# x, bias and the decay product put together in the output by DMAs, two of them accumulating, instead of by GpSimd additions

## The chip, the cores and the metric

The kernel runs on one core of one Trainium2 chip. The metric is the device time of one execution in microseconds (us). PE is TensorE (PEld its weight loads), DVE is VectorE, ACT is ScalarE, POOL is GpSimd and SP is SyncE. All times inside an execution are counted from the start of the profiled span.

## The reference

All of it is float32. x has 2048 rows (2 x 1024) of 512 numbers.

```
xn   = layernorm(x)
W    = Wr + Wc                       # 512 x 512, upper triangular, from weight and decay_value
base = x + xn @ W + bias             # the "attention" part with its residual
probs = softmax(xn @ gate_w)         # 8 experts; top 2 kept, their weights normalized
moe(t) = sum over the 2 experts e of weight * (silu(xn w1[e]) * (xn w3[e])) @ w2[e]
out  = base + moe
```

w1 and w3 are 512 x 1792 for each expert and w2 is 1792 x 512.

## The kernel before, in words

The rows are worked in 16 tiles of 128 (NT = 16), in NG = 4 groups of G = 4. The program of each engine is written out by hand, and semaphores alone order the engines. It has a head, in which normalization, routing and the base are made, and a loop over superblocks of up to 640 sorted rows of one expert, in which PE runs the three matrix products in a split form (high and low parts).

**Loads.** SP loads x in eight DMAs of 512 KB into `xs` (L393), with the small inputs between them, among them one broadcast row of bias, `bias_row` (L398). As each tile is normalized, SP stores it to the DRAM tensor `xn_rows` (L404), from which rows are gathered later. The four `xn` buffers are reused by the next group, so DVE waits for these stores (L727) before it normalizes the next group's tiles.

**Normalization.** DVE makes statistics (L706, L709), ACT the square root (L563), DVE the normalized tile (L728). PE transposes it (L943), ACT copies the transpose into `xnT` (L558), and PE multiplies with the gate (L973) and turns the logits (L961).

**Routing.** DVE alone computes softmax, top 2, ranks, the table of superblocks and the slot of each row (L766 to L876). PE adds two prefix products once the choice is known (L995, L996), and 32 small products, in four parts, turn the slots into a table of row numbers (L1001); DVE makes `ids` of it (L895). POOL then copies five columns (L498) and issues five indirect gathers of 256 KB (L504). PE transposes the gathered rows (L943) and the superblock loop starts (L1039).

**The base.** PE fills its time in the routing with 16 decay products (L983), three ahead of the prefix products, nine between these and the table's, three behind the table's, and the last behind the transposes. ACT copies each from PSUM to one of four buffers `decay_out` (L592), which lie in the weight buffer `raw[2]`. POOL first adds bias to each tile of `xs` in place (L474, 16 instructions, as the normalized tiles come), then the decay product (L481, 16), and stores each group of four tiles to `out`, 1 MB a group (L484). The last of these groups comes behind the gathers in POOL's order. Later the superblocks add their rows to `out` by accumulating indirect DMAs (L542).

**The weights.** SP loads the weights in chunks of three 512 KB DMAs (L412, L414). The first two chunks are loaded as soon as the table of superblocks is there; the third goes to `raw[2]`, so SP first waits (L422) until all 16 tiles of the base are added. ACT makes the high part of a chunk (L607, L613) and waits for the chunk to be loaded. ACT's order in the head is: twelve decay copies, chunk 0, wait for the table, the first part of chunk 1, three decay copies, five copies of gathered rows, the last decay copy, and then the superblocks. Before these it waits for the first three stores of the base (L636), and in their second step for the last (L647), since `silu`, `g` and `gT` lie over `xs`.

Of the kernel before, what the change touches and what calls it, by code (L numbers as in the profile page):

```python
# [26 lines left out]
F32 = mybir.dt.float32  # L27
# [3 lines left out]
ALU = mybir.AluOpType  # L31
ACT = mybir.ActivationFunctionType
AX_X = mybir.AxisListType.X
ds = bass.ds

P = 128
# [22 lines left out]
def decay_moe_kernel(nc, x, weight, bias, decay_value, gate_w, w1, w2, w3, out):  # L59
    B, S, D = x.shape  # L60
    T = B * S
    E, _, M = w1.shape
    NT = T // P
# [9 lines left out]
    G = 4  # L73
    NG = NT // G
# [3 lines left out]
    W13 = DC * 2 * MC  # L78
    W2E = MP * D
# [11 lines left out]
    USED_CREDIT = 1 + max(-w2_used(n - W2_DIST[n % NCH]) for n in range(1, NCH + 1))  # L91
    DECAY_CREDIT = 2
    XN_CREDIT = 16
    BASE_CREDIT = 4
    G_CREDIT = 2
    SILU_CREDIT = 1
    Y_CREDIT = 1
# [3 lines left out]
    out_tiles = out[0:T, :].rearrange("(g q p) d -> g p q d", p=P, q=G)  # L101
# [4 lines left out]
    with ctx:  # L106
# [30 lines left out]
        o = w2_at[1]  # L137
        power = [place(f"power{k}", [P, D], F32, o + 4 * D * k) for k in range(2)]
        w1_row = place("w1_row", [P, D], F32, o + 8 * D)
        bias_row = place("bias_row", [P, D], F32, o + 12 * D)  # L140
        decay = place("decay", [P, DC, D], F32, o + 16 * D)
        zeros = place("zeros", [P, D], F32, o + (16 + 4 * DC) * D)
        diagonal = place("diagonal", [P, D], F32, o + (20 + 4 * DC) * D)
# [4 lines left out]
        xs = place("xs", [P, NT, D], F32)  # L148
        o = x_at
# [25 lines left out]

        xnT = place("xnT", [P, NT, DC, P], F32, w13_at[2])
        assert NT * D <= 4 * W13

        decay_out = [place(f"decay_out{q}", [P, D], F32, raw_at[2] + 4 * D * q) for q in range(G)]
        assert G * D <= W13 + W2E  # L180

        pick_lane = place("pick_lane", [P, NKT, P], F32, w13_at[1])
        assert NKT * P <= 2 * W13
# [5 lines left out]
        scrap = place("scrap", [P, 16], F32)  # L189
# [52 lines left out]
        w1_loaded = sem("w1_loaded")  # L242
        w0_loaded = sem("w0_loaded")
        gate_loaded = sem("gate_loaded")
        bias_loaded = sem("bias_loaded")
        consts_ready = sem("consts_ready")
        dve_step = sem("dve_step")
        decay_ready = sem("decay_ready")
# [2 lines left out]
        xn_ready = sem("xn_ready")  # L251
# [5 lines left out]
        logits_full = sem("logits_full")  # L257
        decay_full = sem("decay_full")
        decay_out_ready = sem("decay_out_ready")
        bias_added = sem("bias_added")  # L260
        base_ready = sem("base_ready")
        base_stored = sem("base_stored")
        last_base_stored = sem("last_base_stored")
        spare_stored = sem("spare_stored")
# [36 lines left out]
        def expert_of(eng, s):  # L301
            return eng.value_load(tab[0:1, EXPERT_ROW, ds(s, 1)], min_val=0, max_val=E - 1)
# [74 lines left out]
        def decay_bank(t):  # L377


            return decay_ps[t % 2] if t < NT - G else out_ps[1 + t % 2]  # L380
# [7 lines left out]
        @block.sync  # L388
        def _(sp):

            sp.dma_start(dv[:, :], decay_value.rearrange("k a -> a k").to_broadcast([P, 2])).then_inc(dv_loaded, 16)
            for n in range(2 * NG):
                sp.dma_start(xs[:, n * G // 2:(n + 1) * G // 2, :], x_tiles[n]).then_inc(x_loaded[n], 16)  # L393
                if n == 1:
                    sp.dma_start(w1_row[:, :], weight[1:2, :].to_broadcast([P, D])).then_inc(w1_loaded, 16)
                    sp.dma_start(w0_col[:, :], weight[0, :].rearrange("(k p) -> p k", p=P)).then_inc(w0_loaded, 16)
                    sp.dma_start(gate[:, :, :], gate_w.rearrange("(k p) e -> p k e", p=P)).then_inc(gate_loaded, 16)
                    sp.dma_start(bias_row[:, :], bias.rearrange("(a d) -> a d", a=1).to_broadcast([P, D]))\  # L398
                        .then_inc(bias_loaded, 16)

            with sp.Fori(0, NG) as i:
                for q in range(G):
                    sp.wait_ge(xn_ready, i * G + q + 1)
                    sp.dma_start(xn_tiles[ds(i * G + q, 1)].rearrange("a p d -> (a p) d"),  # L404
                                 xn[q][:, :]).then_inc(xn_stored[q], 16)
            sp.wait_ge(tab_ready, 1)

            def load_chunk(expert, c, buf):
                w13_dst = raw[buf][:, 0:W13].rearrange("p (k h m) -> p k h m", k=DC, h=2)
                for h, w in enumerate((w1, w3)):  # L410
                    src = w[ds(expert, 1), :, c * MC:(c + 1) * MC].rearrange("a (k p) m -> (a p) k m", p=P)
                    sp.dma_start(w13_dst[:, :, h, :], src).then_inc(raw_loaded[buf], 16)  # L412
                src = w2[ds(expert, 1), c * MC:(c + 1) * MC, :].rearrange("a (k p) d -> (a p) k d", p=P)
                sp.dma_start(raw[buf][:, W13:W13 + W2E].rearrange("p (k d) -> p k d", k=MP), src)\  # L414
                    .then_inc(raw_loaded[buf], 16)

            expert = expert_of(sp, 0)
            for n in range(2):
                load_chunk(expert, n, RAW_BUF[n])

            sp.wait_ge(base_ready, NT + BASE_CREDIT)
            with sp.Fori(0, NS) as s:  # L422
                with sp.If(size_of(sp, s) > 0):
# [12 lines left out]
        def _(pool):  # L436
# [26 lines left out]
            pool.memset(scrap[:, 5:6], 0.0).then_inc(base_ready, BASE_CREDIT)  # L463

            pool.dma_start(xn_dram[T:T + P, :], zeros[:, :]).then_inc(spare_stored, 16)
            pool.dma_start(out[T:T + P, :], zeros[:, :]).then_inc(spare_stored, 16)

            pool.wait_ge(bias_loaded, 16)
            with pool.Fori(0, NG) as i:
                for q in range(G):  # L470

                    pool.wait_ge(xn_ready, i * G + q + 1)
                    xt = xs[:, ds(i * G + q, 1), :].rearrange("p a d -> p (a d)")
                    pool.tensor_tensor(xt, xt, bias_row[:, :], ALU.add).then_inc(bias_added, 1)  # L474
            pool.wait_ge(bias_added, NT)

            def base_group(i, *stored):
                for q in range(G):
                    pool.wait_ge(decay_out_ready, i * G + (q + 1 + DECAY_CREDIT))
                    xt = xs[:, ds(i * G + q, 1), :].rearrange("p a d -> p (a d)")  # L480
                    pool.tensor_tensor(xt, xt, decay_out[q][:, :], ALU.add).then_inc(base_ready, 1)  # L481

                pool.wait_ge(base_ready, i * G + (G + BASE_CREDIT))
                pool.dma_start(out_tiles[ds(i, 1)].rearrange("a p q d -> (a p) q d"),  # L484
                               xs[:, ds(i * G, G), :]).then_inc(*stored)

            with pool.Fori(0, NG - 1) as i:
                base_group(i, base_stored, 16)

            def lo2(c, s, n):  # L490

# [22 lines left out]
            for q in range(G):  # L514
                pool.wait_ge(xn_stored[q], 16 * NG + XN_CREDIT)
            gather(0)
            base_group(NG - 1, last_base_stored, 16)
            lo2(0, 0, 0)
            with pool.Fori(0, NS) as s:
                size = size_of(pool, s)  # L520
# [31 lines left out]
        def _(act):  # L552
# [16 lines left out]
            for n in range(NG):  # L569
                for t in range(n * G, (n + 1) * G):  # L570
                    turned_out(t)
                if n + 1 < NG:
                    root(n + 1)
                else:

                    act.wait_ge(base_ready, 1)
# [7 lines left out]
            act.wait_ge(y_ready, Y_CREDIT)  # L584
            act.activation(scrap[:, 4:5], scrap[:, 3:4], ACT.Silu)

            def decayed_out(i, q, bank):

                act.wait_ge(decay_full, i * G + q + 1)

                act.wait_ge(base_ready, i * G + (q + 1 - G + BASE_CREDIT))
                act.activation(decay_out[q][:, :], bank[:, :], ACT.Copy).then_inc(decay_out_ready, 1)  # L592

            with act.Fori(0, NG - 1) as i:
                for q in range(G):
                    decayed_out(i, q, decay_bank(q))

            def hi13(s, n, h):

# [26 lines left out]
            act.wait_ge(table_full, 1)  # L626
            for h in range(2):
                hi13(0, 1, h)
            for q in range(G - 1):
                decayed_out(NG - 1, q, decay_bank(NT - G + q))  # L630
            for n in range(TPS):
                turn_hi(0, n, 0)
            decayed_out(NG - 1, G - 1, decay_bank(NT - 1))


            act.wait_ge(base_stored, 16 * (NG - 1))  # L636
# [496 lines left out]
```

## Time and profile before

| what | us |
|---|---|
| median of 3 runs | 1139.93 (1139.77 to 1140.85) |
| the profiled execution, its own time | 1138.5 |
| span of its profile | 1136.9 |
| PE busy in the span | 1088.5 |
| POOL busy in the span | 311.2 |
| start of the superblock loop on PE | 107.5 |

The span is the profiled execution from its first to its last instruction; 1.6 us of that execution's time lie outside it. The profiled execution was 1.4 us shorter than the median of the runs. A busy PE is a PE with matmuls in its pipeline. The share of a DMA window is that of the core's 16 DMA engines, which all queues share.

### The profile page before, as it was taken

How to read it: one execution, taken by the hardware profiler on the slowest of the kernel's cores; microseconds unless marked ns; L12 is line 12 of the kernel's file. 1: busy time of each engine (PE TensorE's matmuls, PEld its weight loads, DVE VectorE, ACT ScalarE, POOL GpSimd, SP SyncE). 2: the span in 40 equal slices, each digit the busy share in tenths (PEclk: the TensorE clock that was granted, in tenths of full speed). 3: DMA queues.
4: the chain of work that ended last, by engine and by line, in shares of the span. 5: the costliest groups of instructions: out<-in, count | busy, mean ns of one | idle time of the engine just before them, and what ended most of it. 6: DMA issues, size and time to landing. Idle time of an engine off the chain costs nothing.

```text
span 1136.9 us, 16754 instructions
## 1 busy us (share of the span) xinstructions
PE 1088.5 (96%) x6032; PEld 929.2 (82%) x6033; DVE 425.9 (37%) x671; ACT 399.8 (35%) x638; POOL 311.2 (27%) x214
## 2 busy tenths in 40 slices
PE   5888999999999999899999999999999999999993
PEld 2466999988888888799898989899998888888882
DVE  7994433334233333242323432333233323333331
ACT  2423333344234333342324332343333433343332
POOL 5555211033113311322103311133101331133103
PEclk9998999999999999999999999999999999999997
DMA  7162623354216411722335403354114523353313
GB/s 259 74 222 78 198 78 112 112 103 157 89 57 168 157 53 60 191 67 103 112 99 108 141 21 111 111 101 157 47 64 157 112 102 111 111 117 132 111 55 42
DMA packets 93074, 126.78 MB, mean 112 GB/s; under 512 B 5792, under 2 KB 65184, under 8 KB 93024
## 3 DMA queue, kind: packets, MB, share of 16 engines
q1 hardware_dynamic: 82992, 100.17, 26.4%
q0 software_dynamic: 10032, 25.96, 10.6%
q8 instruction: 29, 0.48, 0.2%
q14 instruction: 21, 0.17, 0.0%
HBM read 107.76 MB, written 18.35 MB: 111 GB/s over the span
## 4 chain that ended last, share of the span: by engine, by line
PE 91%; DVE 3%; issue 2%; DMA 1%; POOL 1%; ACT 0%; POOLq 0%; SPq 0%; DVEq 0%; ACTq 0%
PE up_ps L1039 57%; PE out_ps L1058 30%; PE up_ps L943 2%; PE out_ps L983 1%; DVE xn L728 1%; PE up_ps L983 1%; DMA xn_rows<-xn 1%; DVE stats L706 1%; DMA xs<-in_L_attn_x_dram 0%; DMA x_rows<-xn_rows,gather_ids 0%; PE out_ps L973 0%; POOL x_rows L504 0%; POOL out_dram L542 0%; POOLq L299 0%; POOL xs L481 0%
## 5 line engine op out<-in xcount | busy, mean ns | idle before, releaser
L1039 PE MATMUL up_ps<-xT_hi,w_hi 128*128 128x272 f32 (+1 forms) x1344 | 433.2, 322 | 3.0 <-issue 3.0
L1039 PE MATMUL up_ps<-xT_lo,w_hi 128*128 128x272 f32 (+1 forms) x1344 | 433.3, 322 | 0.0
L1039 PE MATMUL up_ps<-xT_hi,w_lo 128*128 128x272 f32 (+1 forms) x1344 | 433.3, 322 | 0.0
L493 POOL TENSOR_TENSOR w_lo<-w_raw,w_hi 128x1024 fp32r<-128x1024 f32 x57 | 151.9, 2665 | 680.6 <-ACT w_hi L613 680.6
L920 DVE TENSOR_TENSOR g<-up_ps,silu 128x272 f32<-128x272 f32 (+1 forms) x168 | 88.1, 525 | 512.6 <-PE up_ps L1039 512.6
L1039 PEld LDWEIGHTS up_ps<-xT_hi,w_hi 128*128 128x128 f32 x1344 | 253.2, 188 | 21.7 <-issue 3.3
L1039 PEld LDWEIGHTS up_ps<-xT_lo,w_hi 128*128 128x128 f32 x1344 | 253.1, 188 | 18.4
L1039 PEld LDWEIGHTS up_ps<-xT_hi,w_lo 128*128 128x128 f32 x1344 | 253.2, 188 | 17.4
L654 ACT ACTIVATE gT_hi<-g 128x272 fp32r<-128x272 f32 (+1 forms) x168 | 83.8, 499 | 340.1 <-DVE g L920 340.1
L1058 PE MATMUL out_ps<-w_hi,gT_hi 128*128 128x512 f32 (+1 forms) x504 | 198.0, 393 | 0.0
L1058 PE MATMUL out_ps<-w_hi,gT_lo 128*128 128x512 f32 (+1 forms) x504 | 196.9, 391 | 0.0
L1058 PE MATMUL out_ps<-w_lo,gT_hi 128*128 128x512 f32 (+1 forms) x504 | 196.8, 390 | 0.0
L650 ACT ACTIVATE silu<-up_ps 128x272 f32<-128x272 f32 (+1 forms) x168 | 77.7, 463 | 260.5 <-PE up_ps L1039 260.5
L883 DVE TENSOR_TENSOR w_lo<-w_raw,w_hi 128x1024 fp32r<-128x1024 f32 x116 | 136.9, 1222 | 21.4 <-ACT w_hi L607 21.4
L927 DVE TENSOR_TENSOR gT_lo<-g,gT_hi 128x272 fp32r<-128x272 f32 (+1 forms) x168 | 94.7, 564 | 94.8 <-ACT gT_hi L654 94.8
L607 ACT ACTIVATE w_hi<-w_raw 128x1024 fp32r<-128x1024 f32 x116 | 115.7, 1044 | 10.5 <-PE out_ps L1001 10.5
L1058 PEld LDWEIGHTS out_ps<-w_hi,gT_lo 128*128 128x128 f32 (+1 forms) x504 | 90.2, 179 | 24.8
L1058 PEld LDWEIGHTS out_ps<-w_hi,gT_hi 128*128 128x128 f32 (+1 forms) x504 | 90.2, 179 | 23.2
L1058 PEld LDWEIGHTS out_ps<-w_lo,gT_hi 128*128 128x128 f32 (+1 forms) x504 | 90.2, 179 | 21.2
L542 POOL DMA_INDIRECT out_dram<-x_rows,scatter_ids x36 | 56.6, 1573 | 64.7 <-ACT x_rows L668 57.4
L613 ACT ACTIVATE w_hi<-w_raw 128x1024 fp32r<-128x1024 f32 x57 | 59.5, 1044 | 0.0
L504 POOL DMA_INDIRECT x_rows<-xn_rows,gather_ids x45 | 44.8, 995 | 18.5 <-issue 11.0
(135 smaller groups left out, 416.6 us busy)
## 6 DMA issues: line engine op xcount, KB each, us to landing
w_raw<-in_L_ffn_w_dram SPq DMA_DIRECT2D x174, 512.0 KB, 5.5
xs<-in_L_attn_x_dram SPq DMA_DIRECT2D x8, 512.0 KB, 8.5
xn_rows<-xn SPq DMA_DIRECT2D x16, 256.0 KB, 2.1
out_dram<-xs POOLq DMA_DIRECT2D x4, 1024.0 KB, 6.2
x_rows<-xn_rows,gather_ids POOLq DMA_INDIRECT x45, 5.7
out_dram<-x_rows,scatter_ids POOLq DMA_INDIRECT x36, 5.5
w_row<-in_L_attn_weight_dram SPq DMA_DIRECT2D x1, 256.0 KB, 5.5
bias_row<-in_L_attn_bias_dram SPq DMA_DIRECT2D x1, 256.0 KB, 5.5
```

The costliest lines, as they stand in the source:

```text
L493: pool.tensor_tensor(w2_lo[W2_BUF[c]][:, :], raw[RAW_BUF[c]][:, W13:W13 + W2E], w2_hi[W2_BUF[c]][:, :].bitcast(F32), ALU.subtract).then_in ...
L504: pool.indirect_dma_start(xg[j][:, :], None, xn_dram, bass.IndirectOffsetOnAxis(ap=gather_ids[:, j:j + 1], axis=0))\
L542: pool.indirect_dma_start(out, bass.IndirectOffsetOnAxis(ap=scatter_ids[:, j:j + 1], axis=0), y[j][:, :], None, compute_op=ALU.add).then_i ...
L607: act.activation(w13_hi[W13_BUF[c]][:, part], raw[b][:, part], ACT.Copy).then_inc(hi13_done, 1)
L613: act.activation(w2_hi[W2_BUF[c]][:, :], raw[RAW_BUF[c]][:, W13:W13 + W2E], ACT.Copy)\
L650: act.activation(silu[u % 2][:, 0:n], up_bank(2 * u)[:, 0:n], ACT.Silu)\
L654: act.activation(gT_hi[step % 2][:, mb, first:first + n], g[u % 2][:, 0:n], ACT.Copy)\
L883: ins = dve.tensor_tensor(w13_lo[W13_BUF[c]][:, part], raw[RAW_BUF[c]][:, part], w13_hi[W13_BUF[c]][:, part].bitcast(F32), ALU.subtract)
L920: dve.tensor_tensor(g[u % 2][:, 0:n], up_bank(2 * u + 1)[:, 0:n], silu[u % 2][:, 0:n], ALU.mult).then_inc(g_ready, 1)
L927: dve.tensor_tensor(gT_lo[step % 2][:, mb, run], g[u % 2][:, 0:n], gT_hi[step % 2][:, mb, run].bitcast(F32), ALU.subtract).then_inc(gT_rea ...
L1039: last = pe.matmul(bank[:, 0:n], lhs[:, block], rhs[:, k, first:first + n], start=(i == 0), stop=(i == 3 * DC - 1))
L1058: last = pe.matmul(out_ps[j][0:rows, :], lhs[:, k, j * P:j * P + rows], rhs[:, part], start=(c == 0 and k == 0 and i == 0), stop=(c == NCH ...
```

## The change

Bias, x and the decay product no longer meet in SBUF. POOL, through its own DMA queue, writes the bias row from DRAM into all 512 rows of a group of `out` (1 MB, DRAM to DRAM), when both loads of x of that group have landed. When that has landed, it issues a second DMA that adds the group's `xs` to `out`, and when that has landed too and ACT has copied the four decay products of the group over `xs`, a third that adds those. So there are 12 DMAs of 1 MB in place of 4, eight of them accumulating, and the 32 additions of POOL are gone. The buffers `decay_out` and `bias_row`, and the load of the latter, are gone as well; ACT's copy of a decay product waits for the group's x to have been added instead of for a free buffer; SP no longer waits before the third chunk of weights. A small wait of ACT (L576) uses another semaphore.

```
-                    sp.dma_start(bias_row[:, :], bias.rearrange("(a d) -> a d", a=1).to_broadcast([P, D]))\
-                        .then_inc(bias_loaded, 16)
...
-            sp.wait_ge(base_ready, NT + BASE_CREDIT)
...
-            pool.wait_ge(bias_loaded, 16)
-            with pool.Fori(0, NG) as i:
-                for q in range(G):
-
-                    pool.wait_ge(xn_ready, i * G + q + 1)
-                    xt = xs[:, ds(i * G + q, 1), :].rearrange("p a d -> p (a d)")
-                    pool.tensor_tensor(xt, xt, bias_row[:, :], ALU.add).then_inc(bias_added, 1)
-            pool.wait_ge(bias_added, NT)
-
-            def base_group(i, *stored):
-                for q in range(G):
-                    pool.wait_ge(decay_out_ready, i * G + (q + 1 + DECAY_CREDIT))
-                    xt = xs[:, ds(i * G + q, 1), :].rearrange("p a d -> p (a d)")
-                    pool.tensor_tensor(xt, xt, decay_out[q][:, :], ALU.add).then_inc(base_ready, 1)
-
-                pool.wait_ge(base_ready, i * G + (G + BASE_CREDIT))
-                pool.dma_start(out_tiles[ds(i, 1)].rearrange("a p q d -> (a p) q d"),
-                               xs[:, ds(i * G, G), :]).then_inc(*stored)
-
-            with pool.Fori(0, NG - 1) as i:
-                base_group(i, base_stored, 16)
+            for n in range(NG):
+                pool.wait_ge(x_loaded[2 * n], 16)
+                pool.wait_ge(x_loaded[2 * n + 1], 16)
+                pool.dma_start(out[n * G * P:(n + 1) * G * P, :],
+                               bias.rearrange("(a d) -> a d", a=1).to_broadcast([G * P, D])).then_inc(bias_stored[n], 16)
+            for n in range(NG):
+                pool.wait_ge(bias_stored[n], 16)
+                pool.dma_start(out_tiles[n], xs[:, n * G:(n + 1) * G, :], accum_op=ALU.add).then_inc(x_added[n], 16)
+
+            def add_decayed(n, *added_to_base):
+                pool.wait_ge(x_added[n], 16)
+                pool.wait_ge(decay_out_ready, (n + 1) * G + DECAY_CREDIT)
+                pool.dma_start(out_tiles[n], xs[:, n * G:(n + 1) * G, :], accum_op=ALU.add).then_inc(*added_to_base)
+
+            for n in range(NG - 1):
+                add_decayed(n, base_stored, 16)
...
             gather(0)
-            base_group(NG - 1, last_base_stored, 16)
+            add_decayed(NG - 1, last_base_stored, 16)
...
-            def decayed_out(i, q, bank):
-
-                act.wait_ge(decay_full, i * G + q + 1)
-
-                act.wait_ge(base_ready, i * G + (q + 1 - G + BASE_CREDIT))
-                act.activation(decay_out[q][:, :], bank[:, :], ACT.Copy).then_inc(decay_out_ready, 1)
+            def decayed_out(t, bank):
+
+                act.wait_ge(decay_full, t + 1)
+                act.wait_ge(x_added[t // G], 16)
+                act.activation(xs[:, t, :], bank[:, :], ACT.Copy).then_inc(decay_out_ready, 1)
```

## Rows read from the trace of the kernel before

**Rows 1.** The chain that ended last, in order of time: start, length, what.

```profile
12.06 7.18 DMA xn_rows<-xn
...
54.07 0.49 PE out_ps L995 x2
...
54.78 3.43 PE out_ps L983 x8
...
73.73 2.17 PE out_ps L983 x8
...
97.90 3.68 DMA x_rows<-xn_rows,gather_ids
...
107.50 24.17 PE up_ps L1039 x192
```

**Rows 2.** DVE in order of time: start, busy, line, operation.

```profile
19.36 3.95 DVE L728 TENSOR_SCALAR xn<-xs,mv,rstd 128x512 f32<-128x512 f32 x4 [0.34 <-DMA xn_rows<-xn]
...
48.37 1.33 DVE L778 TENSOR_TENSOR route<-rev,route_v 128x128 f32<-128x128 f32 x1
...
77.34 2.30 DVE L871 TENSOR_TENSOR pick_lane<-lane_iota,lane_f 128x1024 f32<-128x1024 f32 x1
...
84.86 1.21 DVE L871 TENSOR_TENSOR pick_lane<-lane_iota,lane_f 128x1024 f32<-128x1024 f32 x1
```

**Rows 3.** Line L728 alone: least, median and longest of one, in ns.

```profile
L728 DVE TENSOR_SCALAR xn<-xs,mv,rstd x16: 539/938/1492, 11.3 to 37.5; 128x512 f32<-128x512 f32 x16
```

**Rows 4.** POOL in order of time.

```profile
12.10 5.41 POOL L474 TENSOR_TENSOR xs<-xs,bias_row 128x512 f32 x4 [6.64 <-DVE xn L728]
...
48.29 1.26 POOL L481 TENSOR_TENSOR xs<-xs,decay_out 128x512 f32 x1 [6.47 <-ACT decay_out L592]
...
79.23 0.77 POOL L484 DMA_DIRECT2D out_dram<-xs  x1 [0.68 <-POOL xs L481]
91.02 1.11 POOL L498 COPY gather_ids<-ids 128x5 uint32<-128x5 uint32 x1 [11.03 <-DVE ids L895]
```

**Rows 5.** Windows: stretch, its length, busy times, granted clock, DMA share, GB/s.

```profile
1.00:20.00 19.00, 6.99 (x20) 3.50 (x21) 13.80 (x41) 4.44 (x8) 9.74 (x22) 1.00 0.91 327
20.00:44.00 24.00, 21.05 (x89) 8.34 (x87) 22.47 (x41) 10.37 (x19) 16.91 (x12) 1.00 0.36 136
9.00:20.00 11.00, 6.99 (x20) 3.50 (x21) 9.94 (x24) 2.69 (x5) 5.41 (x4) 1.00 1.04 397
44.00:61.00 17.00, 14.03 (x50) 8.89 (x50) 14.82 (x50) 4.84 (x9) 5.14 (x4) 0.90 0.00 0
243.00:255.00 12.00, 12.00 (x55) 9.93 (x54) 2.30 (x4) 2.99 (x6) 6.27 (x5) 1.00 0.87 110
244.70:245.20 0.50, 0.50 (x4) 0.39 (x3) 0.00 (x0) 0.04 (x1) 0.21 (x1) 1.00 1.00 184
```

**Rows 6.** DMA queues from 67 to 86 us: packets, MB, share of 16 engines.

```profile
q1 hardware_dynamic: 2656, 3.15, 50.8%
```

**Rows 7.** Waits of SP's own queue up to 110 us: total, times, longest.

```profile
SPq L422 <- POOL xs L481: 37.9, 1, 37.9
```

**Rows 8.** ACT in order of time.

```profile
47.53 0.58 ACT L592 ACTIVATE decay_out<-up_ps 128x512 f32<-128x512 f32 x1
...
89.86 2.00 ACT L607 ACTIVATE w_hi<-w_raw 128x1024 fp32r<-128x1024 f32 x2 [10.50 <-PE out_ps L1001]
...
120.52 2.00 ACT L607 ACTIVATE w_hi<-w_raw 128x1024 fp32r<-128x1024 f32 x2
```

**Rows 9.** DMA issues of the whole span: KB each, median us to landing.

```profile
xn_rows<-xn SPq DMA_DIRECT2D x16, 256.0 KB, 2.1
```

**Rows 10.** PE in order of time, the last part of the table.

```profile
87.51 2.31 PE L1001 MATMUL out_ps<-pick_tile,pick_lane 128*128 128x150 f32 x16 [0.90 <-DVE pick_tile L876]
```

**Rows 11.** DMA queues from 75 to 79 us (q0 POOL's, q1 SP's).

```profile
q0 software_dynamic: 266, 1.04, 63.9%
q1 hardware_dynamic: 504, 0.54, 38.0%
```

More of the change, by code:

```diff
@@ L93, in decay_moe_kernel @@
     XN_CREDIT = 16
-    BASE_CREDIT = 4
     G_CREDIT = 2
@@ L139, in decay_moe_kernel @@
         w1_row = place("w1_row", [P, D], F32, o + 8 * D)
-        bias_row = place("bias_row", [P, D], F32, o + 12 * D)
         decay = place("decay", [P, DC, D], F32, o + 16 * D)
@@ L177, in decay_moe_kernel @@
         assert NT * D <= 4 * W13
-        decay_out = [place(f"decay_out{q}", [P, D], F32, raw_at[2] + 4 * D * q) for q in range(G)]
-        assert G * D <= W13 + W2E
         pick_lane = place("pick_lane", [P, NKT, P], F32, w13_at[1])
@@ L244, in decay_moe_kernel @@
         gate_loaded = sem("gate_loaded")
-        bias_loaded = sem("bias_loaded")
         consts_ready = sem("consts_ready")
@@ L259, in decay_moe_kernel @@
         decay_out_ready = sem("decay_out_ready")
-        bias_added = sem("bias_added")
-        base_ready = sem("base_ready")
+        bias_stored = [sem(f"bias_stored{n}") for n in range(NG)]
+        x_added = [sem(f"x_added{n}") for n in range(NG)]
         base_stored = sem("base_stored")
@@ L462, in _ @@
             pool.memset(scrap[:, 2:4], 0.0).then_inc(y_ready, Y_CREDIT)
-            pool.memset(scrap[:, 5:6], 0.0).then_inc(base_ready, BASE_CREDIT)
+            pool.memset(scrap[:, 5:6], 0.0).then_inc(consts_ready, 1)
             pool.dma_start(xn_dram[T:T + P, :], zeros[:, :]).then_inc(spare_stored, 16)
             pool.dma_start(out[T:T + P, :], zeros[:, :]).then_inc(spare_stored, 16)
-            pool.wait_ge(bias_loaded, 16)
-            with pool.Fori(0, NG) as i:
-                for q in range(G):
-                    pool.wait_ge(xn_ready, i * G + q + 1)
-                    xt = xs[:, ds(i * G + q, 1), :].rearrange("p a d -> p (a d)")
-                    pool.tensor_tensor(xt, xt, bias_row[:, :], ALU.add).then_inc(bias_added, 1)
-            pool.wait_ge(bias_added, NT)
-            def base_group(i, *stored):
-                for q in range(G):
-                    pool.wait_ge(decay_out_ready, i * G + (q + 1 + DECAY_CREDIT))
-                    xt = xs[:, ds(i * G + q, 1), :].rearrange("p a d -> p (a d)")
-                    pool.tensor_tensor(xt, xt, decay_out[q][:, :], ALU.add).then_inc(base_ready, 1)
-                pool.wait_ge(base_ready, i * G + (G + BASE_CREDIT))
-                pool.dma_start(out_tiles[ds(i, 1)].rearrange("a p q d -> (a p) q d"),
-                               xs[:, ds(i * G, G), :]).then_inc(*stored)
-            with pool.Fori(0, NG - 1) as i:
-                base_group(i, base_stored, 16)
+            for n in range(NG):
[12 more added lines that the diff above has]
+                add_decayed(n, base_stored, 16)
             def lo2(c, s, n):
@@ L574, in _ @@
                 else:
-                    act.wait_ge(base_ready, 1)
+                    act.wait_ge(consts_ready, 13)
                     act.activation(scrap[:, 6:7], scrap[:, 5:6], ACT.Exp)
@@ L585, in _ @@
             act.activation(scrap[:, 4:5], scrap[:, 3:4], ACT.Silu)
-            def decayed_out(i, q, bank):
-                act.wait_ge(decay_full, i * G + q + 1)
-                act.wait_ge(base_ready, i * G + (q + 1 - G + BASE_CREDIT))
-                act.activation(decay_out[q][:, :], bank[:, :], ACT.Copy).then_inc(decay_out_ready, 1)
-            with act.Fori(0, NG - 1) as i:
-                for q in range(G):
-                    decayed_out(i, q, decay_bank(q))
+            def decayed_out(t, bank):
+                act.wait_ge(decay_full, t + 1)
+                act.wait_ge(x_added[t // G], 16)
+                act.activation(xs[:, t, :], bank[:, :], ACT.Copy).then_inc(decay_out_ready, 1)
+            for t in range(NT - G):
+                decayed_out(t, decay_bank(t))
             def hi13(s, n, h):
@@ L628, in _ @@
                 hi13(0, 1, h)
-            for q in range(G - 1):
-                decayed_out(NG - 1, q, decay_bank(NT - G + q))
+            for t in range(NT - G, NT - 1):
+                decayed_out(t, decay_bank(t))
             for n in range(TPS):
                 turn_hi(0, n, 0)
-            decayed_out(NG - 1, G - 1, decay_bank(NT - 1))
+            decayed_out(NT - 1, decay_bank(NT - 1))
             act.wait_ge(base_stored, 16 * (NG - 1))
```

## The prediction

> **What bounds the kernel now.** I read the chain of waits first, in order of time. From 107.50 us on it is PE alone: the loop's 192 first products follow each other without a gap for 24.17 us, and the rest of the span goes on like that [rows 1]. The loop keeps its work, so the change can only move the start of the loop: what it is worth is read before 107.5 us. There the chain has four parts. The first normalized row tile waits 7.18 us to be stored, until 19.24; then DVE works until the logits are there; the prefix products come at 54.07 and the nine decay products behind them run from 54.78 to 75.90; the last gather lands at 101.58, 5.92 us before the loop [rows 1].
>
> Next I read DVE and POOL in order of time, side by side, because DVE's instructions of one line have two lengths. The 128x1024 comparison takes 2.30 us at 77.34 and 1.21 us at 84.86 [rows 2]; the normalization takes 539 ns at best and 938 in the middle [rows 3]. The long ones lie under POOL's additions: the 128x128 comparison at 48.37 ends at 49.70, just behind POOL's addition from 48.29 to 49.55, and the long normalizations run beside the bias additions, 5.41 us for four [rows 2, 4]. So POOL's additions hold DVE up. Last I read the windows for the DMA engines: full from 9 to 20 us (share 1.04 at 397 GB/s), 0.36 from 20 to 44, empty from 44 to 61 [rows 5].
>
> **The change: what it frees.** Twelve of the DVE instructions in the routing are stretched, one for each decay addition up to 78 us, the first at 48.37 and the last at 77.34 [rows 2]. Against their unstretched neighbours the twelve lose 11.9 us: 3.1 in the three before the choice, 7.7 in the eight between the prefix products and the first part of the table, 1.1 in the last. All of it goes. A group of four normalizations takes 3.95 us [rows 2] where 4 x 0.55 = 2.2 would do [rows 3]: about 1.65 us in each of four groups go as well. POOL itself loses 32 additions of 1.3 to 1.5 us and gains eight DMA issues at 0.77 us [rows 4]; POOL is not what ends last, so this counts for nothing, its cover being the 11 us that it idles before the ids [rows 4]. ACT's twelve copies keep their length.
>
> **What it adds: DMA time.** All queues share the 16 engines, so I count the time for which all 16 are busy, from the first packet (about 2.9 us) up to the last gathered row.
> - Front traffic: 0.91 x 19 = 17.3 us, less the bias row that is no longer loaded (0.26 MB at 397 GB/s, 0.7): 16.6 [rows 5].
> - The other row stores: 0.36 x 24 = 8.6 [rows 5].
> - Four bias copies of 1.05 MB. No DRAM to DRAM copy is in this trace. Below: at the 397 GB/s of the loads, 2.6 us each; above: at an accumulate's 184 GB/s, 5.7 [rows 5]. I take 2.6, since a copy reads once and writes once as a load does: 10.6.
> - Accumulates into DRAM: the loop's scatters are the nearest row. At their best they run 184 GB/s with the engines full: 5.7 us for 1.05 MB. Over five of them, 1.31 MB take 0.87 x 12 = 10.4 us, so 8.4 for 1.05 MB, starts included [rows 5]. A scatter starts anew every 256 KB; here 1 MB goes in one piece and mostly queues behind another, so I take 6.0. Four of x: 24.0. Three of decay products ahead of the gather: 18.0.
> - Chunks of weights: two took 0.508 x 19 = 9.65 us [rows 6], so three take 14.5. The third now follows at once, since SP's wait of 37.9 us for the base [rows 7] is gone. It is first used at 120.52 [rows 8], so loading it early gains nothing.
> - The five gathers: 1.31 MB, 3.3 us.
>
> The sum is 95.6 us. The third chunk is last in SP's queue, and I let half of it (2.4) fall behind the gathers: 93.2. The queues are almost never empty (x is still being added when the first decay group is ready), so this ends at 2.9 + 93.2 = 96.1, and the last row lands 1.4 us later: a row store of 256 KB takes 2.1 [rows 9], of which 0.7 is transfer. That is 97.5 against 101.58: **4.1 us earlier**.
>
> **Does the compute side allow that?** The front first. The first row store waits behind the loads of x [rows 1], and two bias copies and part of a third now come between, 2.1 to 2.6 MB at 397 GB/s: 5.3 to 6.6 us, I take 5.7. DVE waits for that store before it normalizes the second group (at 19.36 [rows 2]), so the second group ends 5.7 us late. Groups three and four win back 1.65 each, 3.3; beside the accumulates of x their row stores come later, for which I give back 1.3. So the logits are 3.7 us late. The choice then comes at 54.07 + 3.7 - 3.1 = 54.7, but PE is in its third decay product until 51.8 + 3.7 = 55.5: prefix products at 55.5, 1.4 late. Nine decay products at 2.17 [rows 1] end at 54.78 + 1.4 + 19.5 = 75.7; the first of them took 3.43 because PE had stood still and its clock had dropped, and it no longer stands still. DVE's first part of the table is ready at 76.7 + 1.4 - 7.7 = 70.4, ahead of PE, and the others keep ahead. So the table is four times 2.31 [rows 10] behind 75.7: 84.9, against 89.82, 4.9 earlier. The gathers are issued 4.9 earlier, behind the accumulates in POOL's queue, and the DMA sum above, with its 4.1, comes last.
>
> **New waits.** ACT's copy of a decay product waits for x to be added. The first is wanted at 47.53 [rows 8]; its accumulate ends near 2.9 + 16.6 + 10.6 + 6 and some row stores, about 39. The cover is 8 us; behind ACT stand PE's third decay product and the prefix products, so without cover each us late is a us lost. The later three have more cover. POOL's third decay accumulate waits for tile 11 (near 76.3), and the gather behind it for ids at 86: 9 us of cover. The last one holds POOL's first low part until about 106, which PE wants at 131 [rows 1]; ACT's waits for the base, ahead of the loop and in its second step, are passed by then. ACT's first part of chunk 1 now stands at 89.86 [rows 8] and waits for that load: a rival.
>
> From 75 to 79 us a base store and a weight load ran together; the store took 63.9% of the engines, the load 38.0% [rows 11]. The Trainium skill (DMA: Bandwidth & Descriptors, Queues, rings and completion order) says that each engine takes turns between its queues by packets. By that, a queue of long accumulate packets would hold a weight load to about the row's 38%, where even halves give 50%: a rival by which the gain would be 1.3 us in place of 4.1.
>
> **Forecast.** Span 1136.9 - 4.1 = 1132.8, own time of the execution 1134.4. The profiled run of before lay 1.4 us under its median, so against the median the time is 1139.9 - 4.1 = **1135.8 us**. Where accumulates cost 5.7, the queues give 6.2; where they cost 6.25, 2.35. Own range of this case 1133.7 to 1137.6.
>
> **Rivals.**
> 1. *Accumulates at the scatters' rate (slower).* Each 0.1 us on an accumulate is 0.7 us on the gather, since seven stand ahead of it in POOL's queue. At 6.6 us the gain is gone, above 6.9 the kernel is slower by more than 0.2%; at 8.4 it is 7 x 2.4 - 4.1 = 12.7 slower, 1152.6. For it: the mean over five scatters [rows 5]. Against it: their full-speed window, and the small pieces. Its likeliest place is half-way, 7.5 us: 6.4 slower, 1146.3.
> 2. *Chunk 1 late (no change).* Chunks 0 and 1 can be issued at about 66. At 38.0% of the engines [rows 11] their 9.65 us take 25.4, until 91.4, and 92.8 with landing; ACT's 2.00 us put the copies of the last decay products at 95, PE's transposes behind them at 98, and the loop at 106.2: 1.3 us gained, 1138.6. At half of the engines they land at 86.7 and cost nothing.
> 3. *Bias copies at 5.7 us.* 12.4 us more of DMA, most of it in the front, where it delays the logits by 8 to 10 us more, and the queue by up to 12: 1144 to 1148. For it: both sides are in DRAM. Against: the broadcast rows of the front come at the full rate [rows 5].
> 4. *The front is not delayed.* If row stores pass the bias copies, the table comes 8.6 earlier, but the DMA sum stays: 4.1, or 6.2 with cheap accumulates, 1133.7.
>
> **Chances.** Forecast with rival 4: 0.48. Rival 2, and small errors that cancel: 0.20. Rival 1: 0.22, and rival 3: 0.10. Two kernels of this length can be told apart by about 0.2%, 2.3 us; so faster 0.48, same 0.20, slower 0.32. The range reaches from 1133.3, a little under rival 4's time, to 1147.5, past the middle of rivals 1 and 3; beyond it are 0.05 below and 0.13 above.
>
> **What would show it.** In the trace after: no DVE instruction of the routing over its short length; L728 at 0.55; the first row store landing near 25 us; the prefix products at 55 to 56; the nine products without a gap; the table at about 85; the DMA engines at a share near 1 from 3 to 96 us; the last gather at 97 to 98; the loop at about 103.4 and from there the same length. Wrong would make it: 1 MB accumulates longer than 6.9 us of full engines, ACT waiting for x or for chunk 1, a DRAM copy far from 397 GB/s, or queues that stand empty between the accumulates.

## The result and the profile after

| what | before | after |
|---|---|---|
| median beside each other, us | 1139.85 (6 runs) | 1161.24 (6 runs, 1160.04 to 1161.76) |
| span of the profile, us | 1136.9 | 1158.3 |
| logits of the last group on PE | 44.70 | 75.06 |
| prefix products | 54.07 | 82.15 |
| end of the table on PE | 89.82 | 110.20 |
| start of the superblock loop | 107.50 | 128.16 |
| from the loop's start to the end | 1029.4 | 1030.1 |

The changed kernel is slower: ratio 1.0188 with an interval of 1.0178 to 1.0199, so 21.4 us. The forecast was a gain of 4.1 us with a range up to 1147.5. It missed both the sign and the range.

The table says where: the loop starts 20.66 us later and then takes as long as before. The logits are 30.4 us late, and 9.7 of these are won back between the logits and the loop. The chain of waits after (start, length, what), beside [rows 1]:

```profile
16.10 32.44 DMA xn_rows<-xn
...
49.35 10.90 DMA xn_rows<-xn
...
61.06 7.68 DMA xn_rows<-xn
...
75.06 0.41 PE out_ps L946 x4
...
82.15 0.22 PE out_ps L980 x2
...
96.26 19.84 DMA w_raw<-in_L_ffn_w_dram
...
128.16 11.97 PE up_ps L1024 x95
```

The row stores on this chain are the fourth, the eighth and the twelfth; the fourth, of 256 KB, takes 32.44 us, and the two later ones, none of which stood on the chain before, add 10.90 and 7.68. The first one lands at about 40.3 us, just before DVE's second group at 40.38, where it landed at 19.24. The waits up to 130 us (total, times, longest) and DVE in order of time say the same from the side of the engines, beside [rows 2]:

```profile
DVE xn L713 <- DMA xn_rows<-xn: 35.9, 10, 21.5
POOL out_dram L463 <- DMA xs<-in_L_attn_x_dram: 28.1, 4, 10.5
ACT w_hi L592 <- DMA w_raw<-in_L_ffn_w_dram: 10.7, 1, 10.7
```

```profile
11.13 1.91 DVE L713 TENSOR_SCALAR xn<-xs,mv,rstd 128x512 f32<-128x512 f32 x4
40.38 0.55 DVE L713 TENSOR_SCALAR xn<-xs,mv,rstd 128x512 f32<-128x512 f32 x1 [21.54 <-DMA xn_rows<-xn]
...
97.40 1.22 DVE L856 TENSOR_TENSOR pick_lane<-lane_iota,lane_f 128x1024 f32<-128x1024 f32 x1
```

DVE's own work is as short as was hoped: 1.91 us for four normalizations against 3.95, 1.22 us for the comparison against 2.30 [rows 2]. But it waits 35.9 us for row stores. The windows, beside [rows 5] (stretch, length, busy times, granted clock, DMA share, GB/s):

```profile
1.00:20.00 19.00, 7.49 (x21) 3.93 (x22) 11.41 (x38) 4.32 (x8) 5.53 (x20) 1.00 0.92 235
20.00:44.00 24.00, 4.10 (x12) 1.65 (x10) 1.75 (x3) 1.19 (x2) 5.23 (x5) 0.65 1.01 216
44.00:61.00 17.00, 9.85 (x34) 4.07 (x33) 6.24 (x19) 4.36 (x8) 1.26 (x1) 0.69 1.06 204
```

The two last columns are the ones to read together. From 1 to 20 us the DMA engines are as busy as before (0.92 against 0.91) and move 235 GB/s in place of 327. From 20 to 61 us they are full and move 204 to 216. So something in their work takes longer for each byte; the windows don't say what. The granted clock of TensorE, as a share of the higher of its two levels (1.2 and 2.4 GHz), is 0.65 in the mean of 20 to 44 us, where PE has 4.10 us of work in 24. From 80 to 120 us, where the products are, it is 0.99, and PE is not on the chain before 69.45, so the clock doesn't explain the loss. The issues by kind (KB each, median us to landing), beside [rows 9], and the two new lines of POOL by themselves:

```profile
out_dram<-xs POOLq DMA_DIRECT2D x8, 1024.0 KB, 18.2
xs<-in_L_attn_x_dram SPq DMA_DIRECT2D x8, 512.0 KB, 14.4
out_dram<-in_L_attn_bias_dram POOLq DMA_DIRECT2D x4, 1024.0 KB, 15.2
xn_rows<-xn SPq DMA_DIRECT2D x16, 256.0 KB, 10.1
```

```profile
L463 POOL DMA_DIRECT2D out_dram<-in_L_attn_bias_dram x4: 623/635/672, 7.2 to 35.4; - x4
DMA to landing us min/median/max: 14.3/15.2/17.2
```

Everything that lies beside the bias copies is late: the loads of x (14.4 us against 8.5 before), and so the issue of the next bias copy (POOL waits 28.1 us for x), the first row stores, and the accumulates of x. The median of the row stores (10.1 against 2.1) is not the bias copies' alone, as the later ones lie beside the accumulates.

### The profile page after: what moved, and what is told of

Its sections match the earlier page's. It is cut to its first block, busy times and chain, and to the rows that moved or that the text cites. A ratio compares the mean times of both kernels' runs of the same rounds, so it can differ in the third digit from the quotient of the medians.

```text
span 1158.3 us, 16635 instructions
## 1 busy us (share of the span) xinstructions
PE 1090.4 (94%) x6032; PEld 930.7 (80%) x6033; DVE 404.5 (35%) x671; ACT 399.6 (34%) x638; POOL 277.2 (24%) x190
## 4 chain that ended last, share of the span: by engine, by line
PE 88%; DMA 7%; DVE 1%; issue 1%; SPq 1%; ACT 1%; POOLq 0%; POOL 0%; ACTq 0%; DVEq 0%
PE up_ps L1024 56%; PE out_ps L1043 30%; DMA xn_rows<-xn 4%; DMA w_raw<-in_L_ffn_w_dram 2%; PE up_ps L928 2%; PE out_ps L968 1%; DMA xs<-in_L_attn_x_dram 0%; PE up_ps L968 0%; SPq L396 0%; PE out_ps L958 0%; POOL out_dram L529 0%; DVE xn L713 0%; SPq L404 0%; POOLq L293 0%; ACT xT_hi L604 0%
## 5 line engine op out<-in xcount | busy, mean ns | idle before, releaser
L592 ACT ACTIVATE w_hi<-w_raw 128x1024 fp32r<-128x1024 f32 x116 | 115.7, 1044 | 10.7 <-DMA w_raw<-in_L_ffn_w_dram 10.7
L928 PE MATMUL up_ps<-ident,xn 128*128 128x128 f32 x64 | 12.8, 357 | 39.5 <-DVE xn L713 39.4
## 6 DMA issues: line engine op xcount, KB each, us to landing
xs<-in_L_attn_x_dram SPq DMA_DIRECT2D x8, 512.0 KB, 14.4
xn_rows<-xn SPq DMA_DIRECT2D x16, 256.0 KB, 10.1
```

Of the source, the lines that this page charges most:

```text
L592: act.activation(w13_hi[W13_BUF[c]][:, part], raw[b][:, part], ACT.Copy).then_inc(hi13_done, 1)
L928: last = pe.transpose(dst[:, k * P:(k + 1) * P], src[:, k * P:(k + 1) * P], ident[:, :])
```

## The experiments

Two explanations stood against each other. *The bias copy itself*: 1 MB copied out of one 2 KB row of DRAM holds the engines much longer than 1 MB of anything else. *The amount*: twelve DMAs of 1 MB in place of four, eight of them accumulating, are too much for the front, wherever the bias comes from.

### Each DMA by itself

A program of DMAs alone; the whole computation is left out. POOL issues one and waits for it, then the next.

> Leaves the whole computation out: only DMAs of 1 MB from POOL's queue, one after the other, each waited for; then a 1 MB load on SP's queue alone and beside four of them. Theory A (one DRAM row read 512 times is slow): the bias copy takes 10 us or more alone, the copy of 512 different DRAM rows, the store from SBUF and the store of one SBUF row 4 to 6 us each. Theory B (DRAM to DRAM is slow, whichever rows): both DRAM copies 10 us or more. Theory C (the rate is fine, turn-taking between the queues is not): both 4 to 6 us alone, and the SP load, about 4.5 us alone, takes over 10 beside any of POOL's DMAs. All: one accumulate alone 7 to 8 us, two in a row 13 to 14.

POOL in order of time; the distance from one start to the next is the time of one DMA:

```profile
6.84 0.81 POOL L51 DMA_DIRECT2D out_dram<-in_L_attn_bias_dram  x1 [6.39 <-DMA bias_row<-in_L_attn_bias_dram]
17.64 0.51 POOL L54 DMA_DIRECT2D out_dram<-in_L_attn_x_dram  x1 [10.00 <-DMA out_dram<-in_L_attn_bias_dram]
23.07 0.81 POOL L57 DMA_DIRECT2D out_dram<-xs  x1 [4.92 <-DMA out_dram<-in_L_attn_x_dram]
28.16 0.77 POOL L60 DMA_DIRECT2D out_dram<-bias_row  x1 [4.28 <-DMA out_dram<-xs]
33.19 1.32 POOL L63 DMA_DIRECT2D out_dram<-xs  x1 [4.26 <-DMA out_dram<-bias_row]
42.40 1.31 POOL L65 DMA_DIRECT2D out_dram<-xs  x1 [7.89 <-DMA out_dram<-xs]
43.17 1.84 POOL L66 DMA_DIRECT2D out_dram<-xs  x1
56.51 0.10 POOL L71 MEMSET scrap<- 128x1 f32 x1 [11.50 <-DMA out_dram<-xs]
```

The bias copy lands after 10.5 us, 512 neighbouring rows of x after 5.1, a store from SBUF after 4.8, one row of SBUF repeated 512 times after 4.7. An accumulate (L63) lands after 8.9; of two queued ones (L65, L66) the second lands 5.1 us behind the first. So the bias copy is the odd one. The single accumulate missed the expected 7 to 8 us. Theory C fell too: a 1 MB load on SP's queue lands after 5.4 us alone and after 9.6, 8.1, 5.9 and 6.1 beside the bias copy, the rows of x, the store and the accumulate, never over 10. This run left a gap: the copy of neighbouring rows moved in larger pieces, in 32 packets where the bias copy has 272. The last run below closes it.

### The bias out of SBUF, and rows of x in its place

Two kernels that keep all twelve DMAs and their order, and change the source of the bias copy alone. The first:

```
+ sp.dma_start(bias_row[:, :], ...to_broadcast([P, D])).then_inc(bias_loaded, 16)
...
- pool.dma_start(out[n * G * P:(n + 1) * G * P, :],
-                bias.rearrange("(a d) -> a d", a=1).to_broadcast([G * P, D])).then_inc(bias_stored[n], 16)
+ pool.dma_start(out_tiles[n], bias_row[:, :].unsqueeze(1).to_broadcast([P, G, D])).then_inc(bias_stored[n], 16)
```

> The changed kernel with one edit: the bias row is loaded into SBUF once, as before the change, and the four copies go from SBUF to the output. Theories A and B: the first row store lands near 25 us instead of 48.5, logits 3 to 5 us later than before the change, time 1136 to 1142 us. Theory C: POOL's queue still takes its turns, the first row store lands after 40 us, time over 1150.

The second copies the group's 512 rows of x from DRAM in place of the bias row, so it leaves the bias out and has x twice in the output:

```
-                bias.rearrange("(a d) -> a d", a=1).to_broadcast([G * P, D])).then_inc(bias_stored[n], 16)
+                xf[n * G * P:(n + 1) * G * P, :]).then_inc(bias_stored[n], 16)
```

> The changed kernel with the bias copies reading 512 different DRAM rows (rows of x) instead of one row 512 times; the output then holds twice x and no bias. Theory A: as with bias from SBUF, 1136 to 1143 us. Theory B and theory C: as the changed kernel, 1158 to 1163.

Measured: 1140.44 us (ratio to before 1.0002, 0.9992 to 1.0011) and 1140.25 (1.0001, 0.9992 to 1.0011). Both agree with each other and with the kernel before, and both are about 21 us faster than the changed kernel, with the same twelve DMAs (and in the first one load of the bias row more). So the source of the bias copies costs 20.8 us, whether it is then SBUF or other rows of DRAM: the amount doesn't explain the loss. In the trace, the kernel with the bias out of SBUF moves 6.61 MB from 9 to 25 us (413 GB/s); the changed one needs from 9 to 36 us for 6.29 MB (233 GB/s). The chain with the bias out of SBUF, and DVE's first tiles of the second group:

```profile
12.60 14.77 DMA xn_rows<-xn
...
30.12 9.96 DMA xn_rows<-xn
...
55.47 0.41 PE out_ps L950 x4
...
109.68 20.37 PE up_ps L1028 x162
```

```profile
25.39 0.55 DVE L717 TENSOR_SCALAR xn<-xs,mv,rstd 128x512 f32<-128x512 f32 x1 [8.12 <-DMA xn_rows<-xn]
27.46 1.62 DVE L717 TENSOR_SCALAR xn<-xs,mv,rstd 128x512 f32<-128x512 f32 x3 [1.52 <-DMA xn_rows<-xn]
```

The first row store lands at 25.3 us, as forecast (25); the one on the chain, until 27.4, is the second. The logits come at 55.47, where the forecast had 48.4. That is 10.8 us later than before the change, and the expectation of this run, 3 to 5, was missed. So even with a cheap bias copy the front is 7.1 us later than was forecast, and nearly all of that comes behind the first row store: DVE waits 8.1 us for that one, and 9.4 us in seven waits for later ones.

### No bias and no accumulating of x

What is left of that: the bias is left out of the output, and x is stored plainly, so of the first eight DMAs four remain.

```
- pool.dma_start(out[n * G * P:(n + 1) * G * P, :], bias...).then_inc(bias_stored[n], 16)
- for n in range(NG):
-     pool.wait_ge(bias_stored[n], 16)
-     pool.dma_start(out_tiles[n], xs[:, n * G:(n + 1) * G, :], accum_op=ALU.add).then_inc(x_added[n], 16)
+     pool.dma_start(out_tiles[n], xs[:, n * G:(n + 1) * G, :]).then_inc(x_added[n], 16)
```

> Leaves bias out: x is stored plainly from SBUF when it is loaded, and only the decay product is accumulated. It removes the bias copies and the x accumulates together. Theories A and B: the front as before the change or better (first row store before 27 us), the routing without stretched DVE instructions, 1130 to 1136 us. Theory C: still over 1145.

Measured: 1134.01 us, ratio 0.9947 (0.993 to 0.9963). DVE's first tile of the second group:

```profile
23.71 0.55 DVE L709 TENSOR_SCALAR xn<-xs,mv,rstd 128x512 f32<-128x512 f32 x1 [6.54 <-DMA xn_rows<-xn]
```

The first row store lands at 23.6 us, 1.7 earlier than with the bias out of SBUF, and from there to the logits (49.07) it takes 25.5 us and not 30.2. (Before it was 25.5 too, of which about 3.3 was to be won by shorter normalizations: 22.2.) So four bias stores and the accumulating of x, which this run takes out together, cost 6.4 us at the logits, 4.7 of them behind the first row store. With four plain stores of x still in the front, the 3.3 are not won; that these stores are the reason is likely, but not shown.

### The bias added by POOL, one accumulating DMA

POOL adds the bias to `xs` as before, and the decay product alone is left to an accumulating DMA. Nothing is left out. (The lines that go are not shown.)

```
+ for q in range(G):
+     pool.wait_ge(xn_ready, n * G + q + 1)
+     pool.tensor_tensor(xs[:, n * G + q, :], xs[:, n * G + q, :], bias_row[:, :], ALU.add).then_inc(bias_added, 1)
+ for m in {0: [], 1: [0, 1], 2: [2], 3: [3]}[n]:
+     pool.wait_ge(bias_added, (n + 1) * G)
+     pool.dma_start(out_tiles[m], xs[:, m * G:(m + 1) * G, :]).then_inc(x_added[m], 16)
```

> One half of the change undone: POOL adds bias to x in SBUF as before the change, the sum is stored plainly from SBUF (the first two groups only after the second group's additions), and only the decay product is added by an accumulating DMA. If the accumulates of x beside the row stores are what kept the version with bias from SBUF level with the kernel before: logits at 44 to 47 us (55.5 there), no stretched DVE instruction in the routing, table near 81 to 83, 1130 to 1134 us. Rival, that the decay accumulates in front of the gather and chunk 1 eat the gain: 1137 or more.

Measured: 1130.66 us, ratio 0.9925 (0.9911 to 0.994). It is 9.8 us faster than the kernel before. The logits come at 44.81, the prefix products at 51.89, the loop at 98.79. DVE's normalization is long again, as POOL's additions lie beside it:

```profile
11.29 3.83 DVE L719 TENSOR_SCALAR xn<-xs,mv,rstd 128x512 f32<-128x512 f32 x4
```

In the changed kernel this group takes 1.91 us. The Trainium skill (SBUF — State Buffer, Who interferes with whom) has VectorE, in a mode that uses two ports, and GpSimd contend for a shared pair of ports to SBUF, which the one that issues first holds for its whole instruction. The two rows, 3.83 and 1.91 us, agree with that; which ports an instruction used, no run here shows.

### Three variations

The third chunk of weights is loaded only after the gathers (SP waits for `gathered[j]` first):

> As the version with POOL's bias additions, and SP loads the third chunk of weights only when the five gathers have landed. If the third chunk's 1.5 MB in front of the gather cost time: 1 to 3 us less than that version. If chunk 1 beside the accumulates alone sets the start of the loop (the third chunk lies behind it in the same queue): no difference over 1 us.

1129.76 us, 0.9911 (0.9896 to 0.9926); the loop starts at 98.72 in place of 98.79. What holding the chunk back is worth can't be told apart from nothing.

The bias out of SBUF as above, its stores held back until the row stores of the first group have landed (`pool.wait_ge(xn_stored[q], 16 + XN_CREDIT)`), with the late third chunk:

> The version with bias from SBUF, but POOL writes the bias only when the first group's row stores have landed, and the third chunk waits for the gathers. If the queue in the front is what delays the logits: first row store at 19 to 20 us, logits at 46 to 51 instead of 55.5, 1133 to 1137 us. If the accumulates of x delay the later row stores just the same: 1139 or more.

1133.77 us, 0.9949 (0.9936 to 0.9963). The first row store lands at 19.3 us, as early as before, a later one takes 11.44, and the logits come at 49.64. All three sources can be put together by DMAs with a gain of 6.6 us, if the first row stores go ahead; that is 4.0 us less than with POOL's bias additions and the same late third chunk.

POOL's bias additions only after all four tiles of a group are normalized:

> As the version with POOL's bias additions and the late third chunk, but POOL adds bias to a group only when all four of its tiles are normalized, so that the additions lie beside the next group's statistics and not beside the normalization. If an addition of POOL holds up the normalization (0.94 against 0.48 us) but not the statistics: logits 1 to 4 us earlier and 1 to 3 us less than that version; if DVE is not what sets the front: no difference.

1131.1 us, 0.9921 (0.9907 to 0.9934), loop at 99.77: no gain. The normalization of a group is short (1.92 to 2.36 us), and the logits come at 43.69 in place of 44.75. But DVE then makes the decay matrix beside the additions (L740, 4.90 us for four), and the first decay product waits 1.64 us for it.

### ACT's order of chunk 1 and the decay copies

In all these versions chunk 1 lands about 20 us after its issue, beside the decay accumulates, and ACT stands 10.7 to 10.9 us in front of it. This version of the one with the late third chunk lets ACT first copy decay products 12 to 14:

```
+ for t in range(NT - G, NT - 1):
+     decayed_out(t, decay_bank(t))
  for h in range(2):
      hi13(0, 1, h)
- for t in range(NT - G, NT - 1):
-     decayed_out(t, decay_bank(t))
```

> The version with the bias added by POOL and the third chunk held back, and one more change: ACT copies the decay products 12 to 14 before the first part of chunk 1, not after it. Nothing of the computation is left out. Theory A (chunk 1, which lands 20 us after its issue beside the decay accumulates, holds ACT for 10.7 us, and so holds the three products behind the table and with them the transposes and the loop): the first copies of products 12 and 13 come at about 82 and 84 us and not at 88, PE no longer waits 4.2 us for them, and the loop starts 2 to 3 us earlier, near 96, 1126.5 to 1128 us. Theory B (the last gather sets the loop's start anyway, landing near 93): the loop stays within 1 us of 98.7 and the time within 1128.8 to 1130.5.

1129.16 us, 0.9904 (0.989 to 0.9918). ACT in order of time, without and with the change of order:

```profile
85.89 2.00 ACT L600 ACTIVATE w_hi<-w_raw 128x1024 fp32r<-128x1024 f32 x2 [10.71 <-DMA w_raw<-in_L_ffn_w_dram]
87.80 1.07 ACT L586 ACTIVATE xs<-out_ps 128x512 f32<-128x512 f32 x2
```

```profile
82.32 0.60 ACT L586 ACTIVATE xs<-out_ps 128x512 f32<-128x512 f32 x1 [6.96 <-issue]
84.43 0.60 ACT L586 ACTIVATE xs<-out_ps 128x512 f32<-128x512 f32 x1 [1.51 <-PE out_ps L976]
86.59 0.60 ACT L586 ACTIVATE xs<-out_ps 128x512 f32<-128x512 f32 x1 [1.56 <-PE out_ps L976]
87.08 2.00 ACT L600 ACTIVATE w_hi<-w_raw 128x1024 fp32r<-128x1024 f32 x2
```

The copies come earlier, and ACT no longer waits for the chunk. The loop starts at 97.32 in place of 98.72, between the two expectations: 1.4 us, because now the last gather (88.61 to 92.55) is next in the chain. The time lies in theory B's range: the two versions, 1129.76 and 1129.16, can't be told apart. The last decay product behind the gather takes 3.62 us in place of 2.16: from 93.4 to 97.3 us the granted clock is 0.60 in the mean, mostly its lower level, after 7.4 us in which PE had 4.83 us of work.

### One row, few rows, many rows

Again DMAs alone, without the computation. All DRAM to DRAM copies here are in rows of 2 KB that don't lie together in source and destination at once, and the trace has 272 packets for each copy from POOL's queue but one: the 8 rows go in 528, half of them under 512 bytes.

> DMA alone; the whole computation is left out. POOL copies 1 MB at a time, each alone, in pieces of 2 KB: one row of DRAM 512 times; every second row of x, 512 different rows; 64 rows 8 times each; 8 rows 64 times each; one row into SBUF 512 times; 512 rows of x into SBUF; then the one row twice in two queued copies, and once from SP's queue. Theory A (what is slow is reading one and the same DRAM row again and again): 512 different rows land in 5 to 6 us, 64 rows in about the same, 8 rows in between, the one row in 10 to 11 to DRAM and as long into SBUF. Theory B (what is slow is a copy from DRAM to DRAM in 2 KB pieces; the copy of neighbouring rows at 5.1 us was quick because it moved in 64 KB pieces): all four DRAM to DRAM copies take 10 to 11 us, and those into SBUF 5 to 6. Two queued copies of the one row land at about 10 and 18 us by either; from SP's queue 10 to 11.

POOL in order of time: one row 512 times, every second row of x, 64 rows 8 times each, 8 rows 64 times each, one row 512 times into SBUF, rows of x into SBUF, and two queued copies of the one row.

```profile
7.14 0.76 POOL L51 DMA_DIRECT2D out_dram<-in_L_attn_bias_dram  x1 [6.70 <-DMA bias_row<-in_L_attn_bias_dram]
18.14 0.63 POOL L51 DMA_DIRECT2D out_dram<-in_L_attn_x_dram  x1 [10.24 <-DMA out_dram<-in_L_attn_bias_dram]
24.70 0.67 POOL L51 DMA_DIRECT2D out_dram<-in_L_attn_x_dram  x1 [5.93 <-DMA out_dram<-in_L_attn_x_dram]
30.81 0.83 POOL L51 DMA_DIRECT2D out_dram<-in_L_attn_x_dram  x1 [5.44 <-DMA out_dram<-in_L_attn_x_dram]
38.55 0.79 POOL L51 DMA_DIRECT2D ld<-in_L_attn_bias_dram  x1 [6.91 <-DMA out_dram<-in_L_attn_x_dram]
47.90 0.76 POOL L51 DMA_DIRECT2D ld<-in_L_attn_x_dram  x1 [8.56 <-DMA ld<-in_L_attn_bias_dram]
54.13 0.66 POOL L67 DMA_DIRECT2D out_dram<-in_L_attn_bias_dram  x1 [5.46 <-DMA ld<-in_L_attn_x_dram]
54.78 0.65 POOL L68 DMA_DIRECT2D out_dram<-in_L_attn_bias_dram  x1
73.17 0.10 POOL L71 MEMSET scrap<- 128x1 f32 x1 [17.73 <-DMA out_dram<-in_L_attn_bias_dram]
```

From start to start: 11.0, 6.6, 6.1, 7.7, 9.4 and 6.2 us. Different rows are quick, even 64 of them; the one row is slow to DRAM and to SBUF alike. From SP's queue it lands after 10.4 us. The 8 rows are a little slower, but with the engines only 0.52 busy from 34 to 37 us and in other packets, so that isn't the same effect in small. Of the two queued copies the first lands after 11.4 us and the second 7.6 behind it. Three windows of this run (here POOL's busy time, granted clock, DMA share, GB/s), in the one row to DRAM, the one row to SBUF, and every second row of x:

```profile
9.00:17.00 8.00, 0.00 (x0) 1.00 0.84 118
41.00:46.00 5.00, 0.00 (x0) 1.00 0.94 147
21.00:23.00 2.00, 0.00 (x0) 1.00 0.92 328
```

That is the picture of the changed kernel's front: busy engines at a low rate, here at little over a third of that of 512 different rows. So what is slow is reading the one bias row again and again, and it is slow by itself, without another queue beside it. That any row read 512 times is as slow is likely but not shown, as the row was that of the bias each time and never a row of x. Why the chip does so isn't settled by these runs. The Trainium skill (DMA: Bandwidth & Descriptors, Latency and other measured facts) has a row that may be related: copies whose rows lie 4 or 8 MiB apart run at half the rate of those 512 KiB apart (103 against 207 GB/s), which it puts down, as an inference, to streams meeting on one channel of the memory. No run here varies the distance of rows in that way.

## Why the prediction was wrong

**The step that failed** is the term "four bias copies of 1.05 MB", put at 2.6 us each "since a copy reads once and writes once as a load does", with 5.7 as its upper bound. The change reads one row of 2 KB 512 times; the loads and scatters that gave the bounds don't. Alone the copy lands after 10.5 us, and queued behind another 7.6 us after it, with the engines 0.90 busy (56 to 72 us of the last run): beyond the bound. Four times 7.6 - 2.6 is 20 us as an estimate, and the two kernels that change this source alone are 20.8 and 21.0 us faster. Rival 3 had the place (the front, with the logits late), but its reason, that both sides are in DRAM, is refuted by the rows of x, and its price came from the same bound, 1144 to 1148 in place of 1161. What was held against it, that the broadcast rows of the front come at the full rate [rows 5], was no evidence: that window holds 4.4 MB in all (397 GB/s for 11 us), of which the broadcast of the bias row is 0.26, and the one row into SBUF, alone, runs at 147 GB/s.

**A second term was too small**: 1.3 us given back for row stores beside the accumulates of x. With the bias out of SBUF, where the first row store lands as forecast, it takes 30.2 us from there to the logits where 23.5 was forecast. So the term is about 8, of which 4.7 go with the bias stores and the accumulating of x. That is the 7.1 us by which the logits miss the forecast in that kernel. Its loop starts at 109.68 where 103.4 was forecast, and its time is 1140.4 and not 1135.8. There a bias store holds the engines for about the 2.6 us that were forecast (three of them, 3.05 MB, for 46.5% of the 16 us from 9 to 25), so at the forecast price of the bias copies the change gains nothing that can be seen.

**The path was wrong as well.** The forecast let the DMA sum come last, with queues that are almost never empty and the last gather in front of the loop. With the bias out of SBUF the engines move nothing from 60 to 66 us, since x is added and POOL waits 33.7 us for ACT's decay copies. The last steps of the changed kernel's chain go through the load of chunk 1 and ACT (96.26 to 118.67), and no gather is on it.

**What held.** DVE is freed as forecast: from the logits to the table's end it takes 35.1 us (45.1 before, 36.5 forecast). The nine products run without a gap, from 82.4 to 101.9, and the table follows in 8.35 us. From the logits to the loop the changed kernel needs 53.1 us, where the forecast had 55.0. The accumulates were put at 6.0 us. Queued, one lands 5.1 us behind another, and in the changed kernel two of them hold the engines for 63.6% of 18 us (below), 5.7 each. So rival 1, which loses the gain only from 6.6 us on, is out. ACT never waits for x to be added; but as the logits were so late, the 8 us of cover were not put to the test.

**Rival 2 is real, and small.** In the changed kernel chunk 1 lands 19.84 us after its last DMA is issued, and ACT waits 10.7. The queues from 98 to 116 us of the changed kernel (packets, MB, share of 16 engines; q0 is POOL's, q1 SP's), beside [rows 11]:

```profile
q0 software_dynamic: 1056, 2.10, 63.6%
q1 hardware_dynamic: 2054, 2.51, 44.9%
```

The accumulates keep the larger share. The Trainium skill (DMA: Bandwidth & Descriptors, Queues, rings and completion order) has each engine take turns between its queues by packets. The trace agrees in part: the shares are not halves, but SP's queue moves about two packets for each of POOL's here (2054 to 1056) and in [rows 11] (504 to 266). In the version with POOL's bias additions, where this could be tried, taking ACT's wait away moved the loop by 1.4 us, half of the 2.8 that rival 2 gave it.

## What to carry to other kernels

A copy in a shape that the trace doesn't hold (here one DRAM row read 512 times) isn't bounded by the nearest row that it does hold; measure it by itself, or put the row into SBUF first and write it from there, which took 4.7 us alone where a plain store took 4.8. Where the engines are shared, add up what lands in front of the transfer that the chain waits for, and let that transfer go first. The part of a change that frees the critical engine (here the decay additions, 11.9 us of DVE) can be taken without the part that fills the shared one: that version is 9.8 us faster than the kernel before.

## What the runs showed of the hardware

- 1 MB from one 2 KB row of DRAM (the bias) runs at 118 GB/s to DRAM and 147 GB/s to SBUF with the engines 0.84 and 0.94 busy; 512 different rows run at 328 GB/s. 64 rows read 8 times each are as quick as different ones (6.1 us from start to start against 6.6).
- The same repetition costs nothing when the row lies in SBUF: 4.7 us for 1 MB against 4.8.
- A 1 MB accumulate from SBUF into DRAM lands after 8.9 us alone, a store after 4.8, but a second accumulate queued behind it only 5.1 us later.
- POOL needs 1.3 to 1.8 us to issue an accumulating DMA of 1 MB, 0.8 for a plain store (the forecast had 0.77 for both; POOL is not what ends last).
- A 256 KB row store, 2.1 us in the middle before, takes 8.7 with the bias out of SBUF and the accumulates of x, and up to 32.4 in the changed kernel.
